# Down projections of two mixture-of-experts layers as three products of 16-bit halves instead of one 32-bit product

### What is the reference?

```python
def _L0_ffn_ref(x, gate_w, gate_bias, w1, w3, w2, sw1, sw3, sw2):      # 8 experts, 2 shared
    ...
    for e in range(N_EXPERTS):
        gate_e = jnp.sum(jnp.where(idx == e, weights, 0.0), axis=1)
        h = jax.nn.silu(xt @ w1[e].T) * (xt @ w3[e].T)
        y = y + gate_e[:, None] * (h @ w2[e].T)
    z = jax.nn.silu(xt @ sw1.T) * (xt @ sw3.T) @ sw2.T
    return (y + z).reshape(shape)

def _L1_ffn_ref(x, gate_w, gate_b, ew1, ew2, ew3, fc1, fc2, fc3):      # 6 experts, 1 shared
    ...
    for e in range(N_EXPERTS):
        h = jax.nn.silu(xt @ ew1[e].T) * (xt @ ew3[e].T)
        y = y + ge[:, e:e + 1] * (h @ ew2[e].T)
    z = jax.nn.silu(xt @ fc1.T) * (xt @ fc2.T) @ fc3.T
    return (y + z).reshape(orig_shape)
```

### What does the change do?

The down weights are loaded into a scratch region, multiplied by 256 and split once into two float16 halves, `down_hi` and `down_lo`. The activation `v` now carries a factor 16. For each expert ScalarE copies `v` to a float16 `v_hi`, and VectorE subtracts to get a float16 `v_lo`. Both stand in their queues behind the tanh and the two multiplications of the expert two steps later. TensorE forms hi*hi + hi*lo + lo*hi per block of 128 tokens, for the expert three steps back, where it was two. The 32-bit `v` has three buffers, where it had four. The factors are taken out again where the result is added to `x_mix`; in the last piece the gates are scaled once for it.

```diff
--- before.py
+++ after.py
@@ -40,6 +40,7 @@
 SCORE_SCALE = (1.0 / float(np.sqrt(np.float32(HEADS + 64 + 64))), 1.0 / float(np.sqrt(np.float32(HD))))
 SAFE = 60.0
 WS = 256.0
+VS = 16.0
 LN_EPS = 1e-5
 RMS_EPS = float(np.finfo(np.float32).eps)
 MAGIC = float(0x5F3759DF)
@@ -159,7 +160,9 @@
         tern = sb("tern", [P, 5 * 64])
         up_hi = sb("up_hi", [P, sum(TOTAL) * 2 * P], F16)
         up_lo = sb("up_lo", [P, sum(TOTAL) * 2 * P], F16)
-        down = sb("down", [P, sum(TOTAL) * P])
+        down_hi = sb("down_hi", [P, sum(TOTAL) * P], F16)
+        down_lo = sb("down_lo", [P, sum(TOTAL) * P], F16)
+        halves = sb("halves", [P, 4, SEQ], F16)
         gw_hi = sb("gw_hi", [P, 2 * 8], F16)
         gw_lo = sb("gw_lo", [P, 2 * 8], F16)
 
@@ -216,7 +219,10 @@
         gate = sb("gate", [P, 8, NT])
         gate_rows = sb("gate_rows", [8 * NT, P])
         work = sb("work", [P, 16, SEQ])
-        th, u, v = work[:, 0:2, :], work[:, 2:4, :], work[:, 4:8, :]
+        th, u, v = work[:, 0:2, :], work[:, 2:4, :], work[:, 4:7, :]
+        more = work[:, 7, :].bitcast(F16).rearrange("p (k n) -> p k n", n=SEQ)
+        v_hi = [halves[:, 0, :], halves[:, 1, :], halves[:, 2, :]]
+        v_lo = [halves[:, 3, :], more[:, 0, :], more[:, 1, :]]
         gate_cols = [work[:, 8:16, :], sb("gate_cols1", [P, 8, SEQ])]
         g_rows = nc.dram_tensor("g_rows", (8 * NT, P), F32, kind="Internal").ap()
         ps = ctx.enter_context(nc.psum_tensor("ps", [P, 8, 512], F32))
@@ -224,6 +230,7 @@
         NUP = sum(TOTAL) * 2 * P
         raw = work[:].rearrange("p a b -> p (a b)")
         up_raw = raw[:, 0:NUP]
+        down_raw = gate_cols[1][:].rearrange("p a b -> p (a b)")[:, 0:sum(TOTAL) * P]
         tern_raw = raw[0:64, 9 * SEQ:9 * SEQ + 5 * P].rearrange("p (s n) -> p s n", n=P)
         tern_out = raw[0:64, 11 * SEQ:11 * SEQ + 5 * P]
         tb, td, tq = (raw[0:64, k * SEQ:(k + 1) * SEQ].bitcast(BF16)[:, 0:5 * P] for k in (13, 14, 15))
@@ -240,7 +247,8 @@
                          q_written=(48, 48), keys_placed=(16, 16), queries_placed=(16, 16), bound_made=(1, 0), flag_made=(1, 0), maxima_full=(68, 68), maxima_read=(68, 68)),
             gather=dict(mix_normed=(1, 1), mix_hi_made=(1, 1), router_exp=(1, 1), gates_made=(1, 1), gates_written=(16, 16),
                         gates_placed=(16, 16)),
-            experts=dict(tanh_made=TOTAL, v_gated=EXPERTS, down_full=TOTAL, summed=(1, 1), x_stored=(16, 16)))
+            experts=dict(tanh_made=TOTAL, v_gated=EXPERTS, v_hi_made=TOTAL, v_lo_made=TOTAL, down_full=TOTAL,
+                         summed=(1, 1), x_stored=(16, 16)))
         STAGE_OF = {name: stage for stage, names in COUNTS.items() for name in names}
         sems = {n: ctx.enter_context(nc.semaphore(n)) for n in
                 list(STAGE_OF) + ["A_full", "A_read", "B_full", "B_read", "dve_step"]}
@@ -259,7 +267,7 @@
         a_full, a_read, b_full, b_read = (sems[n] for n in ("A_full", "A_read", "B_full", "B_read"))
 
 
-        weights = [(packs["third"], "third"), (up_raw, "w_up"), (tern_raw, "w_tern"), (ident16, "ident16"), (down, "down")]
+        weights = [(packs["third"], "third"), (up_raw, "w_up"), (tern_raw, "w_tern"), (ident16, "ident16"), (down_raw, "down")]
         all_sems = sorted(s.num for s in sems.values())
         assert all_sems == list(range(all_sems[0], all_sems[-1] + 1))
 
@@ -446,7 +454,7 @@
                         if e == 0:
                             pool.wait_ge(sems["gates_placed"], at("gates_placed", i - 1, 16))
                         pool.wait_ge(b_read, use("B", i, "x", k))
-                        nc.gpsimd.tensor_tensor(v[:, k % 4, :], v[:, k % 4, :], gate_cols[part(i, "experts")][:, e, :],
+                        nc.gpsimd.tensor_tensor(v[:, k % 3, :], v[:, k % 3, :], gate_cols[part(i, "experts")][:, e, :],
                                                 ALU.mult).then_inc(sems["v_gated"], 1)
 
                     if numbers[0] == 0:
@@ -534,6 +542,17 @@
                         if k >= 2:
                             act.wait_ge(a_read, use("A", i, "x", k - 2))
                         A(th[:, k % 2, :], ps[:, AB, :], ACT.Tanh, scale=0.5 / WS).then_inc(sems["tanh_made"], 1)
+
+                    def value_hi(i, layer, k):
+
+                        e = k - SHARED[layer]
+                        if e < 0 or i == final:
+                            act.wait_ge(b_read, use("B", i, "x", k))
+                        else:
+                            act.wait_ge(sems["v_gated"], at("v_gated", i, e + 1))
+                        if k >= 3:
+                            act.wait_ge(sems["down_full"], at("down_full", i, k - 2))
+                        A(v_hi[k % 3], v[:, k % 3, :], ACT.Copy).then_inc(sems["v_hi_made"], 1)
 
                     def turn_gates(i, layer):
                         act.wait_ge(b_full, use("B", i, "f_gates"))
@@ -572,6 +591,11 @@
                                     turn_gates(i, s["gather"])
                                 elif name == "x":
                                     expert(i, s["experts"], k)
+                                    if k >= 2:
+                                        value_hi(i, s["experts"], k - 2)
+                                elif name == "x_last":
+                                    value_hi(i, s["experts"], TOTAL[s["experts"]] - 2)
+                                    value_hi(i, s["experts"], TOTAL[s["experts"]] - 1)
 
 
                 @block.vector
@@ -891,18 +915,26 @@
                                                ALU.add, ALU.mult).then_inc(a_read, 1)
                         dve.wait_ge(b_full, use("B", i, "x", k))
                         dve.wait_ge(a_read, use("A", i, "x", k))
-                        if k >= 4:
-                            dve.wait_ge(sems["down_full"], at("down_full", i, k - 3))
-                        V.scalar_tensor_tensor(v[:, k % 4, :], u[:, k % 2, :], 0.5 / (WS * WS), ps[:, BB, :],
+                        if k >= 3:
+                            dve.wait_ge(sems["v_lo_made"], at("v_lo_made", i, k - 2))
+                        V.scalar_tensor_tensor(v[:, k % 3, :], u[:, k % 2, :], 0.5 * VS / (WS * WS), ps[:, BB, :],
                                                ALU.mult, ALU.mult).then_inc(b_read, 1)
+
+                    def value_lo(i, layer, k):
+
+                        dve.wait_ge(sems["v_hi_made"], at("v_hi_made", i, k + 1))
+                        V.tensor_tensor(v_lo[k % 3], v[:, k % 3, :], v_hi[k % 3], ALU.subtract)\
+                            .then_inc(sems["v_lo_made"], 1)
 
                     def add_gated(i, layer):
 
                         x_m = x_mix[part(i, "experts")]
                         dve.wait_ge(sems["down_full"], at("down_full", i, SHARED[layer]))
                         flat = x_m[:].rearrange("p t d -> p (t d)")
-                        link(V.tensor_tensor(flat, ps[:, YB, :], flat, ALU.add))
+                        link(V.scalar_tensor_tensor(flat, ps[:, YB, :], 1.0 / (VS * WS), flat, ALU.mult, ALU.add))
                         dve.wait_ge(sems["gates_made"], at("gates_made", i - 1))
+                        link(V.tensor_scalar(gate[:, 0:EXPERTS[layer], :], gate[:, 0:EXPERTS[layer], :], 1.0 / (VS * WS), None,
+                                             ALU.mult))
                         for e in range(EXPERTS[layer]):
                             k = SHARED[layer] + e
                             dve.wait_ge(sems["down_full"], at("down_full", i, k + 1))
@@ -917,13 +949,15 @@
                     def add_mix(i, layer):
                         dve.wait_ge(sems["down_full"], at("down_full", i, TOTAL[layer]))
                         x_m = x_mix[part(i, "experts")][:].rearrange("p t d -> p (t d)")
-                        V.tensor_tensor(x_m, ps[:, YB, :], x_m, ALU.add).then_inc(sems["summed"], 1)
+                        V.scalar_tensor_tensor(x_m, ps[:, YB, :], 1.0 / (VS * WS), x_m, ALU.mult, ALU.add).then_inc(sems["summed"], 1)
 
                     def split_weights():
 
                         dve.wait_ge(weights_loaded, 16 * len(weights))
                         link(V.tensor_scalar(up_hi[:], up_raw, WS, None, ALU.mult))
                         V.scalar_tensor_tensor(up_lo[:], up_raw, WS, up_hi[:], ALU.mult, ALU.subtract)
+                        link(V.tensor_scalar(down_hi[:], down_raw, WS, None, ALU.mult))
+                        V.scalar_tensor_tensor(down_lo[:], down_raw, WS, down_hi[:], ALU.mult, ALU.subtract)
                         link(V.tensor_scalar(gw_hi[:], gw_raw, WS, None, ALU.mult))
                         V.scalar_tensor_tensor(gw_lo[:], gw_raw, WS, gw_hi[:],
                                                ALU.mult, ALU.subtract).then_inc(sems["weights_split"], 1)
@@ -1031,10 +1065,15 @@
                                     choose(i, s["gather"], int(name[-1]))
                                 elif name == "x":
                                     expert(i, s["experts"], k)
```

(35 more changed lines are left out.)

### Where does the old version spend its time?

How to read it: one execution, slowest core, us unless ns; L and a number is a source line. 1 busy time by engine, 2 the same in 40 slices (tenths; PEclk the granted TensorE clock), 3 DMA queues, 4 the chain that set the end, 5 groups by cost and what they waited for, 6 DMA issues and landing times. The chain is left out here.

```text
span 1007.8 us, 18138 instructions
## 1 busy us (share of the span) xinstructions
PE 867.0 (86%) x6643; PEld 422.8 (42%) x6651; DVE 689.8 (68%) x2066; ACT 569.1 (56%) x833; POOL 156.3 (16%) x132
## 2 busy tenths in 40 slices
PE   6578789999899999998888988898998888899775
PEld 2112224434334343344434545444454545454443
DVE  5483566676766757666758676787878696966676
ACT  2386675675756757664666454455656555556311
POOL 1000002213012030122101303021212111111130
PEclk9688999999999999999999999999999999999988
DMA  6220131121411214112050222204040504040200
GB/s 242 80 72 1 31 138 48 49 84 48 133 47 38 95 49 131 48 38 95 1 179 1 86 95 85 74 18 142 13 147 1 158 1 150 10 120 28 75 5 19
DMA packets 51735, 72.36 MB, mean 72 GB/s; under 512 B 3284, under 2 KB 49148, under 8 KB 49340
## 3 DMA queue, kind: packets, MB, share of 16 engines
q1 hardware_dynamic: 51356, 69.71, 21.6%
q10 hardware_dynamic: 288, 1.45, 0.4%
HBM read 53.90 MB, written 17.26 MB: 71 GB/s over the span
## 5 line engine op out<-in xcount | busy, mean ns | idle before, releaser
L481 ACT ACTIVATE prob<-ps 128x1024 f32<-128x1024 f32 (+3 forms) x512 | 419.9, 863 | 218.0 <-PE ps L1074 116.4
L1089 PE MATMUL ps<-prob,vals 128*32 128x512 f32 (+3 forms) x2048 | 238.6, 535 | 7.3 <-ACT prob L481 4.3
L890 DVE SCALAR_TENSOR_TENSOR work<-work,ps 128x512 f32<-128x512 f32 x136 | 93.4, 687 | 88.0 <-ACT work L536 87.4
L1233 PEld LDWEIGHTS ps<-down,work 128*128 128x128 f32 x1088 | 140.7, 194 | 17.4 <-issue 1.3
L536 ACT ACTIVATE work<-ps 128x512 f32<-128x512 f32 x136 | 81.1, 596 | 114.1 <-PE ps L1212 112.9
L1233 PE MATMUL ps<-down,work 128*128 128x128 f32 x1088 | 143.8, 278 | 0.1
L1068 PE MATMUL ps<-q_st,k_st 32*128 32x512 f16 (+3 forms) x1024 | 118.2, 350 | 25.6 <-ACT prob L481 15.8
L1210 PE MATMUL ps<-f_hi,up_hi 128*128 128x512 f16 x272 | 105.3, 387 | 25.1 <-DVE work L890 6.9
L449 POOL TENSOR_TENSOR work<-work 128x512 f32<-128x512 f32 x56 | 72.7, 1299 | 227.2 <-DVE work L896 227.2
L1211 PE MATMUL ps<-f_lo,up_hi 128*128 128x512 f16 x272 | 103.4, 380 | 0.0
L1212 PE MATMUL ps<-f_hi,up_lo 128*128 128x512 f16 x272 | 103.3, 380 | 0.0
(11 more groups left out here) (178 smaller groups left out, 922.6 us busy)
## 6 DMA issues: line engine op xcount, KB each, us to landing
k_st<-k_rows SPq DMA_DIRECT2D x16, 512.0 KB, 3.9
q_st<-q_rows SPq DMA_DIRECT2D x16, 512.0 KB, 3.8
work<-g_rows SPq DMA_DIRECT2D x4, 2048.0 KB, 7.7
gate_cols<-g_rows SPq DMA_DIRECT2D x4, 2048.0 KB, 7.7
work<-g_rows SPq DMA_DIRECT2D x4, 1536.0 KB, 6.6
gate_cols<-g_rows SPq DMA_DIRECT2D x3, 1536.0 KB, 6.5
k_rows<-khi SPq DMA_DIRECT2D x32, 128.0 KB, 2.4
q_rows<-qhi SPq DMA_DIRECT2D x32, 128.0 KB, 3.1
```

The costliest lines, as they stand in the source:

```text
L481: A(prob[:, j % 3, 2 * half:2 * half + 2, q0:SEQ], ps[:, 2 * half:2 * half + 2, q0:SEQ], ACT.Exp, scale=SCORE_SCALE[layer]).then_inc(sems[ ...
L890: V.scalar_tensor_tensor(u[:, k % 2, :], th[:, k % 2, :], 1.0, ps[:, AB, :], ALU.add, ALU.mult).then_inc(a_read, 1)
L1089: last = mm(ps[32 * hh:32 * hh + 32, OB, q0:SEQ], vh, prob[:, j % 3, hh, q0:SEQ], start=kb == 0, stop=kb == NT - 1)
L1233: done = mm(ps[:, LAST_BANKS[k] if whole else YB, b * P:(b + 1) * P], v[:, k % 4, b * P:(b + 1) * P], down[:, n * P:(n + 1) * P], start=wh ...
```

### What were the times without the change?

| what | value |
| --- | --- |
| median of 3 runs | 1013.39 us (1009.68 to 1017.11) |
| profiled execution, own time | 1009.84 us |
| its span in the trace | 1007.8 us |
| TensorE busy | 867.0 us (86%) |
| VectorE busy | 689.8 us (68%) |
| ScalarE busy | 569.1 us (56%) |
| GpSimd busy | 156.3 us (16%) |
| mean granted TensorE clock | 0.973 of full |

### Faster or slower?

Run time went up by 7.1%.

The kernel became slower: 1085.56 us (median of 4 runs, 1080.15 to 1088.53) against 1012.81 us, ratio 1.0714 with a 95% interval of 1.0685 to 1.0744. The span of the profiled execution is 1085.2 us, 77.4 us more than before.

The account below looks back on a forecast made before the run. The prediction took TensorE to bound the kernel where the change acts. It summed -12 us (shorter down projections), +4 us (queueing) and +3 us (end, weight split, gate scaling) to -5 us: 1008 us, range 992 to 1027.

Parts of the forecast that it names:

- most likely no real change: Whole kernel: within 1% of before had chance 0.41, faster by over 1% 0.32, slower by over 1% 0.27.
- TensorE bounds the kernel where the change acts: Between 300 and 400 us TensorE is busy 93 of 100 us; VectorE has 66, ScalarE 65.
- One expert's down projection, 0.89 us down to 0.70 us: Twelve 16-bit products at 0.06 us save 0.19 us per expert, 26 us over 136 experts; 12 us counted as gained.
- bank A: Closely packed experts: up product, tanh, multiplication, next up product take 2.24 us; about half of layer 0's experts gain nothing.
- 4 us by queueing: 136 copies on ScalarE (82 us) and 136 subtractions on VectorE (94 us), mostly off the path, lose 4 us.
- strongest opposite case: VectorE, near 88 of 100 us in layer 1, becomes the bound: 0.13 us net per expert, 1031 us; slower by over 1%: 0.27.
- +3 us in all: Last down projection waits 1.3 us for copy and subtraction; splitting down weights and scaling gates add VectorE work: +3 us.
- The sum held TensorE's clock at 1.00: TensorE was taken at full clock between 300 and 400 us; the sum had no term for a lower clock.

### Why was the prediction wrong?

The prediction was 1008 us in a range of 992 to 1027, most likely no real change; the measured time is 1085.56 us, 7.1% slower.

The main cause is a wait that the prediction didn't see. The change gave the last two experts of each piece a subtraction on VectorE, at the step of the plan that ends the piece, and made TensorE wait for it. In VectorE's queue that step stands behind the routing chain, the short operations that choose the experts for another piece: in one slot of layer 0 it was sixteen operations from 337.39 to 340.88 us, fourteen of the chain and two of a third piece. TensorE, which reached the same step earlier and had only needed the gated activation before, now stood idle: 43.8 us in 17 places, up to 4.2 us each, and right behind the seven longest its clock was 0.50 of full. Two runs show it from both sides. The kernel before with nothing added but a one-column memset at that place, and TensorE waiting on it, took 1074.1 us (one run) against 1011.7, 62 us more. The changed kernel with only its last two experts' products freed from the wait, reading zeros, took 1033.0 us instead of 1085.6, 52.5 us less.

Point by point:

- **TensorE bounds the kernel where the change acts: right.** With the 16-bit products alone, on constant data and with the waits of before, the kernel took 1002.7 us against 1012.0.
- **One expert's down projection, 0.89 us down to 0.70 us, of which 12 of 26 us would be gained: about right.** In the changed kernel the twelve products start at 321.60, 321.65, 321.71 and so on to 322.21 us, a pitch of 0.056 us, so 0.67 us for one expert; the run with the products alone gained 9.3 us, with about 2 us for splitting the weights in it. The 0.70 was twelve times an estimated 0.06 us, which is 0.72; that would have made 23 us of the 26. The Trainium skill, page "TensorE: Matmul & The Clock Gate", "Wait — 56ns, not 53.3ns?", gives 55.6 ns from start to start for 128 columns at the full clock and 106.7 ns at the half clock. The trace agrees with both: 0.056 us at 321.6 us, and 0.107 us behind the wait at 341.5 us (22 steps from 341.59 to 343.94 us).
- **Where experts follow each other closely, the loop from up product over tanh and multiplication to the next up product (bank A) lasts 2.24 us and doesn't shorten, so about half the experts of layer 0 gain nothing: right.** With the products alone the up products there still start 2.24 us apart (299.09, 301.33, 303.56 us). A piece of layer 0 gained 1.27 us (63.66 down to 62.39), where ten experts at 0.22 us would be 2.2 us.
- **The added copies and subtractions cost 4 us by queueing: too low.** Added alone to the kernel before, with nobody waiting for them, they cost 23 us (1034.8 against 1011.7). They cost nothing per piece in layer 0 (63.66 us with and without), and 21 of the 23 us came behind 500 us, where the stages of layer 1 run and VectorE was busy 78 of 100 us before (800 to 900 us). There a subtraction delayed the copy that frees the attention's bank: TensorE's waits for that copy rose from 8.4 to 21.8 us, and behind one of 2.23 us its clock fell. The prediction had named this as its strongest opposite case, VectorE becoming the bound in layer 1 and the kernel taking 1031 us; the load alone gave about that time.
- **The last wait, the split of the weights and the scaling of the gates, +3 us in all: too low.** The last down projections waited 1.34 us, as predicted (1.3 us). From the sum that ends the last but one piece (980.55 us before, 1055.13 after) to the end the lag grew from 74.6 to 77.4 us, which is 2.8 us already. The split came on top with about 2 us at the start, as measured with the products alone.
- **The step that failed: the account treated the new dependence as work, not as a place in a queue.** It priced the subtraction at 0.69 us and looked for what VectorE work it would delay. It didn't ask what stands ahead of the subtraction at the end of a piece, and so its sum had no term for a wait there except at the very end. The trace of the kernel before had the answer: the last down projections of a piece started at 321.01 us, and the routing chain ran on VectorE from 320.5 to 324.6 us. A TensorE wait placed behind that chain could be estimated from it at about 3.5 us, times 15 pieces 52 us, before any clock. The trace after shows 3.4 us for five pieces of layer 0, 2.5 us for most of layer 1, and 43.8 us in all. The opposite case at 1031 us missed it for the same reason.
- **The sum held TensorE's clock at 1.00: wrong.** It was 0.94 between 200 and 500 us. In the run with the wait alone, 43.3 us of waits cost 62 us in all, and two down projections behind a wait took 3.78 us instead of 2.05.

The parts close: wait 62 us, load 23 us, products and split -9 us make 76 us on 1012, against 73 us measured. The first of them rests on a single run. The changed kernel without the wait was 7 us above the sum of the other two in its median, and level with it in its profiled execution.

Moving steps in the plan gave back only part. With the last copies and subtractions earlier the kernel took 1061.0 us: the waits for the subtraction fell from 43.8 to 13.6 us, and those behind the exponentials rose from 16.6 to 25.4. With the last down projections later it took 1059.4 us, and TensorE waited up to 2.2 us for the gates, 23.3 us in all. This fits a plan whose steps had been placed for each other, with the down projections as what TensorE did while VectorE chose the experts; no run shows by itself why each move gave back only a third.

### What carries over to other kernels?

When a change makes one engine wait for a new result of another, price it by its place in the producer's queue: find when the consumer reaches the wait and what the producer has in hand at that moment. The operation was 0.69 us here, its wait 3.4 us in layer 0. Look above all at the ends of loops, where several results are made in one step that was placed for other reasons. And on TensorE count an idle stretch of this length higher than itself: here 43 us of waits went with a loss of 62 us.

### What did the runs show of the hardware that was not expected?

- TensorE's clock fell also behind waits that were shorter than the 3.4 us ones. In the kernel with the load alone the attention product behind a 2.23 us wait took 1.93 us, where it takes 1.07 at full clock. In the changed kernel without the last wait, the same product took 1.93 us behind a wait of 1.94 us at 677 us, and 1.06 us behind a wait of 1.94 us at 732 us: the same wait went with either level.
- GpSimd's gating multiplication, which the change leaves as it was, became slower. It took 1.27 us (median of 106) before and 1.65 us after, 1.65 us also in the kernel before with the copies and subtractions alone, and 1.27 us in the one with the wait alone, so it is the load and not the waits. In the kernel after:

```profile
320.80 0.69 DVE L926 TENSOR_TENSOR work<-work,halves 128x512 f16<-128x512 f32 x1
...
320.96 1.66 POOL L457 TENSOR_TENSOR work<-work 128x512 f32<-128x512 f32 x1 [0.57 <-DVE work L920]
```

  The subtraction runs beside it, and it is the subtraction that matters: in the changed kernel 99 of the 106 multiplications overlap one and take 1.58 to 1.66 us, and the 7 that overlap none take 1.27 to 1.28 us, six of them with ScalarE's copy beside them. VectorE's subtraction keeps its 0.69 us. Both of its inputs lie in SBUF, while the two multiplications of before each take one from PSUM. The Trainium skill, page "GPSIMD Engine Reference", section 1 ("Specifications"), says that GpSimd shares its SBUF interfaces with VectorE, and that VectorE instructions with two SBUF inputs contend for them. The runs agree, with 0.38 us more for a multiplication that meets a subtraction; nothing here shows that the end of the kernel depended on it, as ScalarE waited only 0.3 us for it.
